# Sparse expert rows through DRAM in place of the dense experts, in an attention and mixture-of-experts block

**Trace summary.** One profiled execution on the slowest core, in us unless ns is written; L12 is line 12 of the kernel. 1 busy time (PEld: TensorE's weight loads), 2 busy tenths in 40 slices (PEclk: granted clock), 3 DMA queues, 4 the chain that ended last, 5 costly groups with the idle time before them and its releaser, 6 DMA issues. The chain is left out here.

```text
span 739.8 us, 12798 instructions
## 1 busy us (share of the span) xinstructions
PE 666.3 (90%) x4648; PEld 419.1 (57%) x4648; DVE 347.6 (47%) x872; ACT 418.3 (57%) x606; POOL 221.2 (30%) x356
## 2 busy tenths in 40 slices
PE   0699998999979999899969999799997999989998
PEld 0577873333957785233667778333386768623348
DVE  6888530500848940330466863050075894124027
ACT  3443248899323326899623324889942332679973
POOL 6504132233312321233330423223331131223324
PEclk9999999899989999999998999999999999979999
DMA  7024018560206006952111601766021600594411
GB/s 252 0 35 56 3 58 114 64 91 1 87 32 88 3 2 114 111 72 30 58 61 21 70 3 58 97 81 91 1 75 44 80 10 3 107 111 57 53 48 67
DMA packets 28309, 44.54 MB, mean 60 GB/s; under 512 B 5266, under 2 KB 21268, under 8 KB 28196
## 3 DMA queue, kind: packets, MB, share of 16 engines
q1 hardware_dynamic: 28228, 43.47, 35.2%
HBM read 13.04 MB, written 4.19 MB: 23 GB/s over the span
## 5 line engine op out<-in xcount | busy, mean ns | idle before, releaser
L867 ACT ACTIVATE probs<-ps 128x1024 f32<-128x1024 f32 x176 | 172.0, 1023 | 22.8 <-PE ps L703 20.2
L703 PE MATMUL ps<-q_stack,k_stack 50*128 50x512 f32 (+3 forms) x768 | 143.1, 424 | 18.4 <-DMA q_stack<-shift_low 8.9
L703 PEld LDWEIGHTS ps<-q_stack,k_stack 50*128 50x128 f32 x768 | 65.2, 189 | 150.9 <-ACT probs L867 84.9
L1041 DVE COPY heads<-ps 128x512 f32<-128x512 f32 x32 | 22.1, 690 | 239.5 <-PE ps L722 239.5
L1125 POOL TENSOR_TENSOR hid_lo<-hidden,hid_hi 128x512 fp32r<-128x512 f32 x48 | 65.9, 1373 | 218.2 <-ACT hid_hi L821 218.2
L867 ACT ACTIVATE more_probs<-ps 128x1024 f32<-128x1024 f32 x112 | 111.2, 1023 | 10.8 <-PE ps L703 9.6
L1137 POOL TENSOR_SCALAR_AFFINE_SELECT probs<-probs 128x256 f32<-128x256 f32 (+1 forms) x128 | 56.8, 456 | 149.4 <-ACT probs L867 147.4
L722 PE MATMUL ps<-probs,values 128*32 128x512 f32 (+3 forms) x928 | 95.7, 510 | 5.4 <-DVE ffn L1017 5.4
L813 ACT ACTIVATE act_gate<-ps 128x512 f32<-128x512 f32 x48 | 28.8, 599 | 94.2 <-PE ps L273 94.2
L1137 POOL TENSOR_SCALAR_AFFINE_SELECT more_probs<-more_probs 128x256 f32<-128x256 f32 (+1 forms) x96 | 39.6, 428 | 83.0 <-ACT more_probs L867 81.7
L722 PE MATMUL ps<-more_probs,values 128*32 128x512 f32 (+3 forms) x608 | 63.2, 515 | 0.0
(11 more groups left out here) (145 smaller groups left out, 1292.2 us busy)
## 6 DMA issues: line engine op xcount, KB each, us to landing
q_stack<-qk_parts SPq DMA_DIRECT2D x96, 128.0 KB, 5.6
k_stack<-qk_parts SPq DMA_DIRECT2D x96, 128.0 KB, 6.1
tokens<-in_x SPq DMA_DIRECT2D x5, 1024.0 KB, 5.6
res<-in_x SPq DMA_DIRECT2D x4, 1024.0 KB, 5.6
out<-res SPq DMA_DIRECT2D x16, 256.0 KB, 2.1
raw<-in_w_qkv SPq DMA_DIRECT2D x1, 768.0 KB, 7.1
raw<-in_w_gate SPq DMA_DIRECT2D x1, 768.0 KB, 8.1
raw<-in_w_up SPq DMA_DIRECT2D x1, 768.0 KB, 9.7
```

The source lines that it names most:

```text
L703: last = nc.tensor.matmul(ps[:, 2 * (n % 2) + side, col:col + q1 - q0], ks[at, p, j * P:(j + 1) * P], qs[at, p, q0:q1], start=True, stop=True)
L867: nc.scalar.activation(prob_slot(n), ps[:, 2 * (n % 2):2 * (n % 2) + 2, :], ACT.Exp).then_inc(exp_done, 1)
```

**Timings so far.**

- time, median of 3: 740.17 us
- the profiled execution's own time: 741.5 us
- its span, mean granted TensorE clock: 739.8 us, 0.972
- TensorE busy (PE): 666.3 us, 90% of the span
- ScalarE busy (ACT): 418.3 us, 57%
- VectorE busy (DVE): 347.6 us, 47%
- GpSimd busy (POOL): 221.2 us, 30%
- DMA queues, share of 16 engines: 35.2%

**Reference program.**

```python
xn = layernorm(x)                                  # x: 4 x 1024 x 256, float32
qkv = einsum('bsd,ed->bse', xn, w_qkv) + b_qkv     # 16 heads of 16
scores = einsum('bhqd,bhkd->bhqk', q, k) / sqrt(16) + causal
s = einsum('bsd,ed->bse', softmax(scores) @ v, w_out) + b_out

scores = einsum('bsd,ed->bse', xn, w_gate_router)  # 8 experts
topk_scores, topk_idx = top_k(scores, 2)
weights = sum(softmax(topk_scores)[..., None] * one_hot(topk_idx, 8), axis=-2)
gate = einsum('bsd,efd->bsef', xn, w_gate_proj)    # 96 hidden features per expert
up = einsum('bsd,efd->bsef', xn, w_up_proj)
hidden = silu(gate) * up
out = einsum('bsef,edf,bse->bsd', hidden, w_down_proj, weights)
return x + s * silu(out)
```

**Modification.** Only the two experts that a token takes are computed. After the router, counts and ranks of the tokens per expert are found with matmuls on 0/1 matrices; from them comes a row number (slot) for each of the 2048 token-expert pairs, with every expert's rows padded to whole tiles of 128. GpSimd scatters the normalised token rows to DRAM with 16 indirect DMAs per sequence. The rows come back in 23 tiles, two at a time (12 pairs), are transposed, multiplied with gate and up weights of the tile's expert (a register holds the expert's number, the weight operand is taken at an offset by it), gated, transposed, multiplied with the down weights, and stored to DRAM. 16 indirect DMAs gather each token's two rows during attention, and VectorE combines them. The routing matmul and the bias of the values are gone (the bias goes into the output bias). The sequences are unrolled in one block with no barrier between them; the output projection of a sequence now comes after the query and key projection of the next one.

```diff
--- before.py
+++ after.py
...
+NTILES = TOPK * S // P + E - 1
+NPAIR = (NTILES + 1) // 2
+ROWS = NTILES * P
...
-OUTPUTS_AFTER = {1: (2, 3), 2: (4,), 3: (5,)}
...
+CHOOSE_AT = 7
...
+GATHER_AT = 10
+TANH_AT = 20
...
+        xs_rows = nc.dram_tensor("xs_rows", (ROWS, D), F32).ap()
+        y_rows = nc.dram_tensor("y_rows", (ROWS, D), F32).ap()
...
+                def load_rows(b, i):
+                    n = tiles_in(i)
+                    if i >= 2:
+                        sp.wait_ge(xs_tready, NPAIR * b + i - 1)
+                    sp.dma_start(xs[:, i % 2, 0:n, :], xs_v[:, 2 * i:2 * i + n, :]).then_inc(xs_loaded[i % 2], 16)
+
+                def store_rows(b, i):
+                    n = tiles_in(i)
+                    sp.wait_ge(y_done, NPAIR * b + i + 1)
+                    sp.dma_start(y_v[:, 2 * i:2 * i + n, :], y[:, i % 2, 0:n, :]).then_inc(y_stored[i % 2], 16)
+
...
+                for b in range(B):
+                    sp.wait_ge(qk_low, NQK * (b + 1))
+                    load_stack(b, 0)
+                    if b:
+                        store_results(b - 1)
+                    sp.wait_ge(scattered, TOPK * NT * 16 * (b + 1))
+                    load_rows(b, 0)
+                    load_rows(b, 1)
+                    if b + 1 < B:
+                        sp.dma_start(tokens[:], x_v[b + 1]).then_inc(x_loaded, 16)
+                    for i in range(2, NPAIR + 3):
+                        if i < NPAIR:
+                            load_rows(b, i)
+                        if i >= 3:
+                            store_rows(b, i - 3)
+                        if i == CHOOSE_AT + 3:
+                            sp.wait_ge(mid_split, b + 1)
+                            load_shift(0)
+                            load_stack(b, 1)
+                            load_shift(1)
+                    sp.wait_ge(gap_top_done, b + 1)
+                    general = sp.value_load(exact[:], min_val=0, max_val=1)
+                    for quad in range(NQ):
+                        with sp.If(general):
...
+                            sp.wait_ge(score_ready, BSTEPS * b + STEPS * (quad + 1))
+                            load_stack(b, quad + 2)
+                            load_shift(quad + 2)
+                    sp.wait_ge(pv_done, BCHUNKS * (b + 1))
+                    sp.dma_start(res[:], x_v[b]).then_inc(res_loaded, 16)
+                store_results(B - 1)
...
+                def scatter(b):
+                    pool.wait_ge(slots_ready, b + 1)
+                    if b == 0:
+                        pool.wait_ge(rows_cleared, 16)
+                    else:
+                        for n in range(2):
+                            pool.wait_ge(xs_loaded[n], 16 * NPAIR // 2 * b)
+                    for t in range(NT):
+                        for k in range(TOPK):
+                            nc.gpsimd.indirect_dma_start(out=xs_rows[:, :], out_offset=bass.IndirectOffsetOnAxis(ap=slot[:, k, t:t + 1], axis=0),
+                                                         in_=tokens[:, t, :], in_offset=None).then_inc(scattered, 16)
+
+                def gather(b, t, k):
+                    to = second[:, t % 2] if k else ffn[:, t, :]
+                    if k == 0 and t >= 2:
+                        pool.wait_ge(comb_done, NT * b + t - 1)
+                    nc.gpsimd.indirect_dma_start(out=to, out_offset=None, in_=y_rows[:, :],
+                                                 in_offset=bass.IndirectOffsetOnAxis(ap=slot[:, k, t:t + 1], axis=0)).then_inc(gathered[t % 2], 16)
...
+                def residual(b, t):
+                    pool.wait_ge(gated_done, NT * b + t + 1)
+                    pool.wait_ge(res_loaded, 16 * (b + 1))
+                    nc.gpsimd.tensor_tensor(res[:, t, :], gated[:, t % 2, :], res[:, t, :], ALU.add).then_inc(res_done[t % 2], 1)
+
+                scatter(0)
+                for b in range(B):
+                    for n in range(BSTEPS):
+                        masks(b, n)
+                        if n == GATHER_AT:
+                            for k in range(2):
+                                pool.wait_ge(y_stored[k], 16 * NPAIR // 2 * (b + 1))
+                            if b:
+                                pool.wait_ge(gated_done, NT * b)
+                        if 0 <= n - GATHER_AT < TOPK * NT:
+                            gather(b, *divmod(n - GATHER_AT, TOPK))
+                    if b + 1 < B:
+                        scatter(b + 1)
...
+                def rank(b):
+
+
+                    o = ps[:, RANK_BANK, 0:(NT + 1) * E]
+                    pe.wait_ge(taken_ready, b + 1)
+                    nc.tensor.matmul(o, before[:], taken[:].rearrange("p t e -> p (t e)"), start=True, stop=False)
+                    for t in range(NT):
+                        last = nc.tensor.matmul(ps[:, RANK_BANK, (t + 1) * E:(NT + 1) * E].rearrange("p (t e) -> p t e", e=E), every[:],
+                                                taken[:, t].unsqueeze(1).to_broadcast([P, NT - t, E]), start=False, stop=(t == NT - 1))
+                    last.then_inc(ranked, 1)
+
...
+                def rows_to_features(b, i):
+                    if i == 0:
+                        pe.wait_ge(owners_ready, b + 1)
+                    for a in range(tiles_in(i)):
+                        owners[a, i % 4] = pe.value_load(owner[0:1, 2 * i + a:2 * i + a + 1], min_val=0, max_val=E - 1)
+                    pe.wait_ge(xs_loaded[i % 2], 16 * (NPAIR // 2 * b + i // 2 + 1))
+                    if i >= 2:
+                        pe.wait_ge(xs_low, NPAIR * b + i - 1)
+                    else:
+                        pe.wait_ge(qk_low, NQK * b + QK_BANKS + i + 1)
+                    for a in range(tiles_in(i)):
+                        for c in range(KD):
+                            last = nc.tensor.transpose(ps[:, i % 2, (a * KD + c) * P:(a * KD + c + 1) * P], xs[:, i % 2, a, c * P:(c + 1) * P], ident[:])
+                    last.then_inc(xs_tready, 1)
+
+                def gate_up(b, i):
+                    pe.wait_ge(xs_low, NPAIR * b + i + 1)
+                    if i >= 2:
+                        pe.wait_ge(hid_done, NPAIR * b + i - 1)
+                    else:
+                        pe.wait_ge(qk_low, NQK * b + QK_BANKS + 2 + i + 1)
+                    if b == 0 and i == 0:
+                        pe.wait_ge(bias_placed, 3 + POOLED - BIAS)
+                    for a in range(tiles_in(i)):
+                        ws = bass.ds(owners[a, i % 4] * GU, GU)
+                        for c in range(KD):
+                            last = three(ps[:, 2 + i % 2, a * GU:(a + 1) * GU], (xst_hi[:, i % 2, a, c], xst_lo[:, i % 2, a, c]),
+                                         (wgu_hi[:, c, ws], wgu_lo[:, c, ws]), c == 0, c == KD - 1)
+                    last.then_inc(gu_ready, 1)
+
+                def hidden_to_features(b, i):
+                    pe.wait_ge(hid_done, NPAIR * b + i + 1)
+                    if i >= 1:
+                        pe.wait_ge(ht_low, NPAIR * b + i)
+                    for a in range(tiles_in(i)):
+                        at = i % 2 * D + a * P
+                        last = nc.tensor.transpose(ps[0:FF, 4, at:at + P], hidden[:, i % 2, a], ident[:])
+                    last.then_inc(ht_ready, 1)
+
+                def down(b, i):
+                    pe.wait_ge(ht_low, NPAIR * b + i + 1)
+                    if i >= 1:
+                        pe.wait_ge(y_done, NPAIR * b + i)
+                    elif b == 0:
+                        pe.wait_ge(w_split, FIRST + 1 + 2)
+                    for a in range(tiles_in(i)):
+                        ws = bass.ds(owners[a, i % 4] * D, D)
+                        last = three(ps[:, 5, a * D:(a + 1) * D], (ht_hi[:, i % 2, a], ht_lo[:, i % 2, a]), (wd_hi[:, ws], wd_lo[:, ws]), True, True)
+                    last.then_inc(down_ready, 1)
+
+                def norms(b, which):
+                    for n in which:
+                        pe.wait_ge(products_done, 3 * b + K_NORM_FIRST.index(n) + 1)
+                        if n == K_NORM_FIRST[0] and b:
...
+                for b in range(B):
+                    for n in range(NQK):
+                        queries_keys(b, n)
+                    if b:
+                        for t in range(NT + 1):
+                            if t < NT:
+                                to_features(b - 1, t)
+                            if t:
+                                project(b - 1, t - 1)
+                    elif b == 0:
+                        pe.wait_ge(bias_ready, 4)
+                    for s in range(NPAIR + 3):
+                        if s < NPAIR:
+                            rows_to_features(b, s)
+                        if 0 <= s - 1 < NPAIR:
+                            gate_up(b, s - 1)
+                        if 0 <= s - 2 < NPAIR:
+                            hidden_to_features(b, s - 2)
+                        if s >= 3:
+                            down(b, s - 3)
```

(197 more changed lines are left out.)

1306 lines of the change are left out of this document (601 added, 705 removed).

**Forecast.** It took TensorE to bound the expert stage and ScalarE attention. Per sequence, +20 +10 +2 less 5 and 7 gave +20 or less, taken as +10: 740 + 40 = 780 us, range 715 to 845.

**Effect.** The kernel now needs 44.6% more time.

The kernel after takes 1071.28 us (median of 4 runs, 1066.7 to 1078.35) against 740.82 us for the kernel before in the same comparison. The ratio is 1.446, with a 95% interval of 1.435 to 1.457: slower by 330 us. The forecast was 780 us, 715 to 845.

A forecast was written before the change was run, and what follows sets the result against it.

The forecast's parts named there:

- Direction: Whole kernel: slower with chance 0.74, faster 0.23, within 0.5% 0.03.
- The exposed load: Expert stage: SP waits for y of pair i-3 before issuing the load TensorE needs next; load 2.1 to 2.5 us.
- The length of a step: Expert stage, one pair: matmuls 2.8, reading y 0.6, load 2.1 to 2.5, register loads 0.5; 6.2 us instead of 2.8.
- the matmuls (2.8 us): Expert stage: TensorE's matmul time within one step of 6.2 us.
- The pace of 0.12 us per matmul: Sparse experts: pace of transposes and 264-column matmuls, applied to all their TensorE work, giving 33 us per sequence.
- register loads: Expert stage: 0.5 us of each 6.2 us step.
- The long steps: Expert stage: 8 steps of 6.2 us and 7 shorter, with fill, norms and bounds 65 us, against 55 dense.
- Ahead of the experts: Before the expert stage: slots, 16 scatters and a load take 27 us, partly hidden; some 20 us lost per sequence.
- Attention: Attention stage: stays at 75 us; gathers, combining and six more tanh calls add 2 us per sequence.
- The last step of the sum: Whole kernel: from +20 us or less per sequence to +10 taken, so 740 + 40 = 780 us.
- part of the waits hidden: Whole kernel: reason given, along with the ends, for taking +10 us per sequence instead of +20 or less.
- TensorE's share: Expert stage: dense matmuls 53 us, sparse ones 33 us; 20 us less per sequence, 80 in all.

**Why the prediction was wrong.**

The main cause of the slowdown is the order of SP's DMA queue in the expert stage, where each step works on one pair of tiles of sorted rows. With the stores of result rows one step later and the stack DMAs (small copies that fill the operands of attention) behind the stage, and nothing else changed, the kernel took 847.1 us instead of 1071.3, and the expert stage 54.6 us instead of 111.0 per sequence. That is 224 of the 330 us. The other 106 us lie ahead of the experts and in attention, and for them the cause is shown only in part.

- **Direction, right.** The prediction said slower, because latency comes in where dense matmuls had kept TensorE busy.
- **The exposed load, right as a mechanism.** It said that SP waits for the results of the step before it issues the next load, so that reading y, issue and load lie open in each step. They do: 0.6 us for the reading, 0.4 us until the load begins, and 2.8 us for the load. With the result rows stored one step later, and nothing else changed, the kernel took 906.3 us.
- **The length of a step, wrong: 6.2 us forecast, 9.2 measured.** The failed term was "the matmuls (2.8 us)". They took 5.3 us, because TensorE, idle for some 4 us in each step, ran the matmuls of the next one at a granted clock of 0.50 (1.2 GHz). The pace of 0.12 us per matmul was taken from a stretch at full clock and carried into a stage that idles. With 24 useless transposes per step to fill the wait, the clock was 1.00, the same matmuls were 0.11 us apart instead of 0.21, the step took 6.9 us, and the whole kernel was 38 us faster. The Trainium skill says in "TensorE: Matmul & The Clock Gate", under "What's actually happening", that "the default state is throttled, and activity releases the throttle". This run agrees with that. The rest of the difference is small: the load, with its issue, took 3.2 us where 2.1 to 2.5 were forecast, and 0.5 us for register loads, which no row had shown, did not add to the step.
- **The long steps, right in number but one far too short.** The prediction counted eight long steps of 6.2 us, or 50 us, and seven short ones. The eight took 87 to 90 us: seven of 7 to 9 us and one of 26.4. It missed that SP issues 22 DMAs for the attention stack, 0.63 us apart, ahead of the last load, for which TensorE waits 21 us. With these DMAs moved behind the stage the kernel took 1015.4 us. In all the stage was forecast at 65 us and took 111.
- **Ahead of the experts, too low.** It forecast that the stretch would grow by 20 us; it grew by 28. It was right that half of the residual additions stand behind the scatters on GpSimd, and right that 12 us leave the end of the sequence (5 for the boundary, 7 of output work; the measured tail shrank by 11.5). The 16 scatters, an estimate of 1.2 us each that no row had shown, take 23 us instead of 19. It missed that the load of sorted rows then stands behind the stores of the previous results on SP's queue: it is issued 9.5 us after the last scatter. Replacing the scatters by plain writes, which leaves out the sorting, shortened the stretch by only 7 us. What moving those stores would give back wasn't run.
- **Attention, too low.** It forecast 2 us more for gathers, combining and tanh; it is 13 us more. ScalarE, which sets the pace there, has 72.1 us of work in the stage, against 71.5 before, so the 13 us are waits and not the tanh work itself. In the 30 us with the gathers ScalarE is busy for 15 and the granted clock is 0.62; GpSimd, between its masks, stops for combined rows by up to 3.8 us at a time. With plain loads on SP in place of the gathers (which leaves out the choice of rows) attention was 5 us shorter, with a new wait of 9.5 us of ScalarE in it. How the rest divides between the gathers, the order of combining and the lower clock stays open.
- **The last step of the sum, wrong by its own numbers.** The terms gave +20 us per sequence, 820 us. The prediction took +10 for "part of the waits hidden" and named no row that hides them. Measured were +83. Even 820 lies far below 1071, so this discount is not what made it wrong.
- **What the sparse experts gave.** TensorE's share was forecast to fall by 20 us per sequence. With SP's order mended the expert stage is 54.6 us against 57.6 for the dense one, and TensorE is busy for 40 of 54 us of it. The gain turned into steps of 3 to 5.5 us, where 2.8 us of matmuls at full clock stand in a chain over ScalarE, VectorE and a load. Fewer matmuls were bought with a stage that is no longer bound by matmuls, and with 106 us elsewhere.

**What to carry to other kernels.**

A DMA queue is a program in order: for every load ask which wait of another transfer stands ahead of it on the same engine, and which step that wait belongs to. Here two such places cost 224 us, and both were moved without touching the arithmetic. The rule in "DMA: Bandwidth & Descriptors" of the Trainium skill, under "Rules for kernel authors", is to issue a DMA early and wait on its semaphore late. Here storing the results one step later, so that the next load went out early, took 39 us per sequence off the expert stage. When work is taken from a stage that keeps TensorE busy, price what is left at half the clock too (here 0.21 us per matmul instead of 0.11) unless the waits are gone, and don't discount a sum of waits without a row that shows them hidden.

**What the runs showed of the hardware.**

- In steps of 9 us with some 4 us of idle time, TensorE's matmuls ran at a granted clock of 0.50, and 67 us of the stage averaged 0.60. With 2.8 us of transposes in each wait a stretch of 40 us was granted 1.00, and the kernel was 38 us faster in spite of them.
- The clock that is granted while TensorE waits can mislead about the matmuls around the wait: it read 0.94 over 3.8 us of idle time, and 0.50 over the 5.3 us of matmuls ahead of it.
- Matmuls of 192 columns, with the weights as the moving operand at an offset from a register, start 0.11 us apart at full clock (with the transposes in the waits), where transposes of 128 columns and matmuls of 264 columns were 0.12 us apart before. No cost of the register offset can be seen in that distance.
- SP issued the 22 DMAs of the attention stack 0.63 us apart (14 us). A load of 256 KB from DRAM landed 2.8 us after its issue (median), a store of that size in 2.1 us; the load right behind the 22 took 6.1 us. The Trainium skill, "DMA: Bandwidth & Descriptors", section "Anatomy of one DMA", puts a fixed cost of about 2.0 us on a DMA, measured there on GpSimd's path. Both medians, on SP's path, lie above it, by 0.8 and 0.1 us.
- Most indirect DMAs of 128 rows of 1 KB kept GpSimd busy for 0.96 us and came 1.26 us apart, but one of the 16 took 3.5 us in three of the four sequences, and all 16 took 23 us.
